# Cross-attention and FFN on one core: attention probabilities transposed by a DRAM round trip and VectorE block transposes in place of TensorE

### What does this kernel compute?

```python
x = x + xattn(ctx, layernorm(x), fs, fs, ln1_w, ln1_b, ln2_w, ln2_b, Wq, Wkv, Wout)
#   q = ln(x) @ Wq, scaled and shifted per head; k, v = split(ln(ctx) @ Wkv)
#   p = softmax(q k^T / 8) over the 64 context rows; out = (p v) @ Wout
x = x + tanh(layernorm(x) @ W @ A1 @ A2 + bias)      # all float32
```

### What does the change do?

The eight TensorE transposes of the probabilities are gone. After GpSimd normalises each half of the probabilities, SyncE's queue writes it to a DRAM scratch (256 KB a half), then reads each half back in four DMAs, in runs of 128 columns (512 bytes), so that what stands in a group of 32 partitions belongs there after a transpose of 32x32 blocks; VectorE makes those block transposes, from SBUF to SBUF, one instruction a half. The columns of M (and so of the scores, the bias and the reductions by head) are stored in another order to suit this, and the rows of N stay as they were. The hi and lo parts of the probabilities are then taken from SBUF instead of PSUM. O comes after the FFN in the slot, now with all four hi blocks of a half before its four lo blocks. The lo part of x (xT_lo) moves from VectorE to GpSimd. GpSimd's subtraction of the maximum is two instructions a half. The order of work in a slot changes on VectorE, ScalarE and GpSimd.

```diff
+    p_scratch = nc.dram_tensor("p_scratch", (2, P, INNER), F32, kind="Internal").ap()
...
+        p_moved, p_turned = sb("p_moved", INNER), sb("p_turned", INNER)
...
+            if has["scores"]:
+                for q in range(2):
+                    sp.wait_ge(s_p[q], t + 1)
+                    sp.dma_start(p_scratch[m % 2][:, q * BANK:(q + 1) * BANK], half_of(S[m % 2], q)).then_inc(s_pw[q], 16)
+                for q in range(2):
+                    sp.wait_ge(s_pw[q], 16 * t + 16)
+                    at_least(sp, s_pt[q], t)
+                    for a in range(4):
+                        src = p_scratch[m % 2].rearrange("(g r) (q a c) -> q a r g c", g=4, q=2, a=4)[q, a]
+                        dst = half_of(p_moved, q)[a * J2:(a + 1) * J2, :].rearrange("p (g c) -> p g c", g=4)
+                        sp.dma_start(dst, src).then_inc(s_pr[q], 16)
...
-            if has["attn"]:
-                if m == 1:
-                    pe.wait_ge(s_nl, t + 7)
-                for q in range(2):
-                    pe.wait_ge(s_p[q], t)
-                    at_least(pe, s_pTl[q], t - 1)
-                    turn(pe, pT_ps[q], half_of(S[(m - 1) % 2], q), s_pT[q])
-            if has["chain"] and not attn_first:
+            if has["chain"]:
                 chain()
             if has["attn"]:
                 at_least(pe, s_x2, t - 1)
+                if m == 1:
+                    pe.wait_ge(s_nl, t + 7)
             if first:
                 fold_n_pe(pe, t, range(4), lambda c: pe.wait_ge(s_sb[c], t + 1) if c < 2 else None)
-            for quarter in range(4):
+            folds = ((2, 3, 4), (5, 6, 7), (8, 9, 10, 11), (12, 13, 14, 15))
+            for q in range(2):
+                ks = range(4 * q, 4 * q + 4)
                 if has["fold_m"]:
-                    fold_m_pe(pe, t + 1, ((2, 3, 4), (5, 6, 7), (8, 9, 10, 11), (12, 13, 14, 15))[quarter],
-                              lambda c: pe.wait_ge(s_pTl[c - 2], t))
-                    if quarter == 0:
+                    fold_m_pe(pe, t + 1, folds[2 * q])
+                    if q == 0:
                         pe.wait_ge(s_bs, (t + 1) // 8 + 1)
                 if has["attn"]:
-                    q, ks = quarter // 2, (2 * quarter, 2 * quarter + 1)
                     pe.wait_ge(s_pTh[q], t)
                     for k in ks:
                         for mv in (N_hi, N_lo):
                             pe.matmul(O_ps[:], pT_hi[:, k * P:(k + 1) * P], n_cols(mv, k),
                                       start=(k == 0 and mv is N_hi), stop=False)
+                if has["fold_m"]:
+                    fold_m_pe(pe, t + 1, folds[2 * q + 1])
+                if has["attn"]:
                     pe.wait_ge(s_pTl[q], t)
                     for k in ks:
                         mm = pe.matmul(O_ps[:], pT_lo[:, k * P:(k + 1) * P], n_cols(N_hi, k), start=False, stop=(k == 7))
-                    if quarter == 3:
+                    if q == 1:
                         mm.then_inc(s_o, 1)
             if has["fold_n"]:
                 fold_n_pe(pe, t, range(4 * first, 8), lambda c: pe.wait_ge(s_sb[c], t + 1) if c < 2 else None)
-            if has["chain"] and attn_first:
-                turn_x2()
-                chain()
...
 
-            def x2T_hi_part():
+            def pT_hi_part(q):
+                at_least(act, s_o, t - 1)
+                act.wait_ge(s_pt[q], t)
+                act.copy(half_of(pT_hi, q), half_of(p_turned, q)).then_inc(s_pTh[q], 1)
+
+            if has["chain"]:
                 act.wait_ge(s_x2T, t - 1)
                 at_least(act, s_f, t - 2)
                 act.copy(x2T_hi[:], x2T_ps[:]).then_inc(s_x2Th, 1)
-
-            if has["chain"] and not attn_first:
-                x2T_hi_part()
-            if has["attn"]:
-                at_least(act, s_o, t - 1)
-                for q in range(2):
-                    act.wait_ge(s_pT[q], t)
-                    act.copy(half_of(pT_hi, q), pT_ps[q][:]).then_inc(s_pTh[q], 1)
-            if has["chain"] and attn_first:
-                x2T_hi_part()
             if has["scores"]:
                 exp(0)
-                if has["following"]:
-                    xT_split_hi(act, t + 1, (m + 1) % 2)
-                if first:
-                    fold_hi(act, t, range(6), s_n, s_nh, N_fold[2])
+            if has["attn"]:
+                pT_hi_part(0)
+            if has["following"]:
+                xT_split_hi(act, t + 1, (m + 1) % 2)
+            if first:
+                fold_hi(act, t, range(6), s_n, s_nh, N_fold[2])
+            if has["scores"]:
                 exp(1)
...
+            def inverse_sums(q):
+                hs = slice(q * H2, (q + 1) * H2)
+                dve.wait_ge(s_ex[q], t + 1)
+                dve.tensor_reduce(row_sum[m % 2][:, hs], heads(half_of(S[m % 2], q)), AX_XY, ALU.add).then_inc(s_sum[q], 1)
+                dve.wait_ge(s_sum[q], t + 1)
+                sums = row_sum[m % 2][:, hs].rearrange("p (h k) -> p h k", h=2).unsqueeze(2).to_broadcast([P, 2, 2, 4])
+                dve.reciprocal(row_inv[m % 2][:, q * H:(q + 1) * H].rearrange("p (h s k) -> p h s k", h=2, s=2),
+                               sums).then_inc(s_inv[q], 1)
+
+            def turn_p(q):
+                dve.wait_ge(s_pr[q], 64 * t)
+                blocks = half_of(p_moved, q).rearrange("p (g k j) -> p k g j", g=4, j=J2)
+                dve.transpose(half_of(p_turned, q).rearrange("p (k g r) -> p k g r", k=4, g=4), blocks).then_inc(s_pt[q], 1)
+
+            def pT_lo_part(q):
+                at_least(dve, s_o, t - 1)
+                dve.wait_ge(s_pTh[q], t)
+                dve.tensor_tensor(half_of(pT_lo, q), half_of(p_turned, q), half_of(pT_hi, q).bitcast(F32),
+                                  ALU.subtract).then_inc(s_pTl[q], 1)
 
             if has["chain"]:
                 dve.wait_ge(s_o, t - 1)
                 dve.tensor_tensor(xr[r2], O_ps[:], xr[r2], ALU.add).then_inc(s_x2, 1)
-                if attn_first:
-                    pT_lo_part()
                 dve.wait_ge(s_x2, t - 1)
                 layernorm_stats(dve, xr[r2], bn2, mv2, var2, s_bn2, s_ag2, s_var2, s_rs2, t - 2, 1.0, EPS,
                                 (lambda: read_scores(0)) if has["scores"] else None)
@@ -931,85 +936,92 @@
                 read_scores(0)
             if has["scores"]:
                 maximum(0)
+            if has["attn"]:
+                turn_p(0)
+            if has["chain"]:
+                dve.wait_ge(s_x2Th, t - 1)
+                at_least(dve, s_f, t - 2)
+                dve.tensor_tensor(x2T_lo[:], x2T_ps[:], x2T_hi[:].bitcast(F32), ALU.subtract).then_inc(s_x2Tl, 1)
             if has["scores"]:
                 read_scores(1)
-            for u, _ in ended(t, m)[:-1]:
-                add_bias(u)
-            if has["chain"] and not attn_first:
-                x2T_lo_part()
             if first:
                 fold_lo(dve, t, range(2), *N_fold)
             if has["scores"]:
                 maximum(1)
+            if first:
+                fold_lo(dve, t, range(2, 8), *N_fold)
+            if has["scores"]:
+                inverse_sums(0)
+            if has["attn"]:
+                pT_lo_part(0)
             if has["fold_m"]:
-                ln1_stats(dve, t + 1, (m + 1) % RING, pT_lo_part)
-            elif has["attn"] and not attn_first:
-                pT_lo_part()
-            if has["chain"] and attn_first:
-                x2T_lo_part()
-            if has["following"] and not has["fold_m"] and not first:
-                ln1_stats(dve, t + 1, (m + 1) % RING, lambda: xT_split_lo(dve, t + 1, (m + 1) % 2))
+                m_dve(dve, t + 1, range(2))
+            if has["attn"]:
+                turn_p(1)
+            if has["scores"]:
+                inverse_sums(1)
+            if has["fold_m"]:
+                m_dve(dve, t + 1, range(2, 4))
+            if has["following"]:
+                ln1_stats(dve, t + 1, (m + 1) % RING, (lambda: pT_lo_part(1)) if has["attn"] else None)
+            elif has["attn"]:
+                pT_lo_part(1)
+            if has["fold_m"]:
+                m_dve(dve, t + 1, range(4, 6))
             if has["fold_n"] and not first:
                 diag_lo(dve, s_vh, s_vp, t // 8)
-            if has["fold_n"] and first:
-                fold_lo(dve, t, range(2, 4), *N_fold)
-                xT_split_lo(dve, 1, 1)
-                fold_lo(dve, t, range(4, 8), *N_fold)
-                ln1_stats(dve, 1, 1)
-            if has["fold_m"]:
-                m_dve(dve, t + 1, range(2))
-            if has["scores"]:
-                for q in range(2):
-                    hs = slice(q * H2, (q + 1) * H2)
-                    dve.wait_ge(s_ex[q], t + 1)
-                    dve.tensor_reduce(row_sum[m % 2][:, hs], heads(half_of(S[m % 2], q)), AX_X, ALU.add).then_inc(s_sum[q], 1)
-                    if has["fold_m"]:
-                        m_dve(dve, t + 1, range(2 + 2 * q, 4 + 2 * q))
```

(141 more changed lines are left out.)

### What does the profiler show before the change?

How to read it: one execution, slowest core, us unless ns; L and a number is a source line. 1 busy time by engine, 2 the same in 40 slices (tenths; PEclk the granted TensorE clock), 3 DMA queues, 4 the chain that set the end, 5 groups by cost and what they waited for, 6 DMA issues and landing times.

```text
span 2287.4 us, 34308 instructions
## 1 busy us (share of the span) xinstructions
PE 2262.3 (99%) x11200; PEld 1897.5 (83%) x11200; DVE 1640.3 (72%) x3259; ACT 807.8 (35%) x1591; POOL 1045.0 (46%) x1107
## 2 busy tenths in 40 slices
PE   7999999999999999999999999999999999999998
PEld 5888888888888888888888888888888888888887
DVE  6667767777776777767677776767777676777765
ACT  3352333334233333433333343333334233332422
POOL 4334445454444445444444545444444544444443
PEclk9999999999999999999999999999999999999999
DMA  6421111111211111121111112111121211112110
GB/s 212 155 96 52 42 60 46 46 60 41 64 41 60 46 46 60 41 64 41 60 46 46 60 41 64 41 60 46 42 63 41 64 41 58 48 41 64 41 56 28
DMA packets 100331, 132.89 MB, mean 58 GB/s; under 512 B 40528, under 2 KB 40784, under 8 KB 100304
## 3 DMA queue, kind: packets, MB, share of 16 engines
q1 hardware_dynamic: 100304, 132.54, 18.0%
HBM read 90.57 MB, written 41.94 MB: 58 GB/s over the span
## 4 chain that ended last, share of the span: by engine, by line
PE 96%; DVE 1%; POOL 1%; issue 1%; ACT 0%; DMA 0%; SPq 0%; POOLq 0%; DVEq 0%; ACTq 0%
PE bank L152 35%; PE bank L821 21%; PE bank L157 18%; PE bank L825 10%; PE bank L696 7%; PE bank L610 3%; PE bank L611 1%; DMA stage_more<-aux_dram 0%; PE bank L618 0%; PE bank L617 0%; POOL area L308 0%; POOL area L310 0%; DVE area L641 0%; PE bank L452 0%; DVE Wq_lo L380 0%
## 5 line engine op out<-in xcount | busy, mean ns | idle before, releaser
L914 DVE SCALAR_TENSOR_TENSOR area<-bank,rs,area 128x512 f32<-128x512 f32 x256 | 192.2, 751 | 325.7 <-PE bank L157 323.5
L987 POOL TENSOR_TENSOR area<-area,row_max 128x512 f32<-128x512 f32 x256 | 267.7, 1046 | 314.0 <-DVE row_max L919 308.9
L152 PE MATMUL bank<-M_hi,xT_hi 128*128 128x512 f32 x1024 | 410.2, 401 | 0.2 <-issue 0.2
L821 PE MATMUL bank<-N_hi,pT_hi 128*128 128x512 f32 x1024 | 402.4, 393 | 0.6 <-ACT pT_hi L855 0.6
L152 PE MATMUL bank<-M_lo,xT_hi 128*128 128x512 f32 x1024 | 400.0, 391 | 0.0
L821 PE MATMUL bank<-N_lo,pT_hi 128*128 128x512 f32 x1024 | 398.9, 390 | 0.0
L825 PE MATMUL bank<-N_hi,pT_lo 128*128 128x512 f32 x1024 | 315.8, 390 | 0.0
L987 POOL TENSOR_TENSOR area<-area,row_inv 128x512 f32<-128x512 f32 x256 | 262.8, 1045 | 87.8 <-DVE row_inv L969 87.8
L993 POOL TENSOR_TENSOR rs<-var,minus_half 128x1 f32<-128x1 f32 x128 | 70.3, 549 | 493.1 <-DVE var L692 485.2
L157 PE MATMUL bank<-M_hi,xT_lo 128*128 128x512 f32 x1024 | 274.7, 390 | 0.0
L847 ACT CAST x2T_hi<-bank 128x512 fp32r<-128x512 f32 x128 | 75.2, 588 | 543.4 <-PE bank L696 543.4
(11 more groups left out here) (125 smaller groups left out, 4174.3 us busy)
## 6 DMA issues: line engine op xcount, KB each, us to landing
area<-x_dram SPq DMA_DIRECT2D x128, 256.0 KB, 2.6
area<-x_turned_dram SPq DMA_DIRECT2D x128, 256.0 KB, 2.8
y_dram<-area SPq DMA_DIRECT2D x128, 256.0 KB, 2.0
kv_scratch<-area SPq DMA_DIRECT2D x32, 256.0 KB, 2.4
area<-kv_scratch SPq DMA_DIRECT2D x32, 256.0 KB, 3.5
area<-wkv_dram SPq DMA_DIRECT2D x5, 512.0 KB, 4.3
area<-ctx_rows_dram SPq DMA_DIRECT2D x8, 256.0 KB, 4.5
stage_more<-wkv_dram SPq DMA_DIRECT2D x3, 512.0 KB, 3.9
```

The source lines that it names most:

```text
L152: mm = eng.matmul(ps, sh, mv, start=(n == 0), stop=False)
L821: pe.matmul(O_ps[:], pT_hi[:, k * P:(k + 1) * P], n_cols(mv, k), start=(k == 0 and mv is N_hi), stop=False)
L914: dve.scalar_tensor_tensor(out=half_of(S[m % 2], q), in0=S_ps[q][:], scalar=rs1[:, 0:1], in1=half_of(bias, q), op0=ALU.mult, op1=ALU.add). ...
L987: pool.tensor_tensor(s, s, row[m % 2][:, q * H2:(q + 1) * H2].unsqueeze(2).to_broadcast([P, H2, CTX]), op).then_inc(s_done[q], 1)
```

### How long did it take before?

| | value |
|---|---|
| time, median of 3 runs | 2289.04 us (2287.48 to 2289.51) |
| span of the profiled execution | 2287.4 us |
| TensorE (PE) busy | 2262.3 us, 99% |
| TensorE's share of the chain that ended last | 96% |
| VectorE (DVE) busy | 1640.3 us, 72% |
| ScalarE (ACT) busy | 807.8 us, 35% |
| GpSimd (POOL) busy | 1045.0 us, 46% |
| DMA queue q1 | 132.54 MB, 18.0% of 16 engines' span |
| granted clock of TensorE | full in all 40 slices (tenths: 9) |

### What happened to the run time?

Change in run time: -2.6%.

The changed kernel takes 2228.72 us (median of 4 runs, 2226.84 to 2230.14) against 2288.8 us before: a ratio of 0.9737 with a 95% interval of 0.9723 to 0.9751, so 60 us faster. The profiled execution's span fell from 2287.4 to 2224.8 us.

A forecast was written before the change was run, and what follows sets the result against it. The prediction took TensorE to bound the kernel, busy 99% of the span and 96% of the chain of waits. Sum: 2289 - 111 (transposes) + 5 (last trip) + 8 (slots folding M) = 2191 us, range 2174 to 2230.

The forecast's parts named there:

- The transposes are worth 128 x 0.87 = 111 us if no other wait takes their place: On TensorE's chain, eight transposes of the probabilities take 0.87 us a slot; without them 128 slots lose 111 us.
- The DRAM trip fits between the slots: First half back some 2.5 us into the next slot, wanted after 4.3; second at about 4.5, wanted after 8.
- the rival that the trip's latency would lengthen every slot: Trip about 4 us longer than estimated, VectorE waits, each slot grows 1 us net, to 2417 us; slower given 0.11.
- the last reciprocal: A tile's last reciprocal, 12.2 us into the slot before, should come at about 11 in the new order.
- The last tile's trip is exposed and costs 5 us: At the kernel's end, the last tile's DRAM trip is exposed and adds 5 us.
- The block transpose costs about 0.7 us on VectorE, and VectorE gets 0.7 us more a slot, net: VectorE gains two block transposes of about 0.7 us each and loses xT_lo's 0.69, against idle stretches of 2.04 and 1.51.
- The slots that fold M give back 5 to 10 us together: In the 15 slots folding M, VectorE is nearly full, so they may give back 5 to 10 us; the sum takes 8.
- GpSimd, busy 46%, has room for xT_lo: GpSimd, busy 46%, can take over xT_lo, a pass of 0.69 us that leaves VectorE; no cost in the sum.

### Why was the prediction right, and its sum 38 us too low?

The kernel is faster because eight 128x128 transposes a tile left TensorE, which bounds it. That is the main cause: the 95 plain slots (a slot is the work for one tile of 128 rows; plain ones fold neither M, made of Wq and K, nor N, made of V and Wout) went from 14.97 to 14.07 us, 86 us in all, and with eight unused transposes put back on TensorE they returned to 14.97 us and the kernel to 2321.9 us, above the 2289 of before.

- **The transposes are worth 128 x 0.87 = 111 us if no other wait takes their place.** Right in mechanism, and in the plain slots also in size: 0.90 us a slot. In 31 of the slots another wait did take their place. The direction and the range (2174 to 2230 us) held; 2228.7 us lies at the range's upper end, and the sum, 2191 us, missed: of the three terms that brought it there one was too small and two were not in the sum at all.
- **The DRAM trip fits between the slots.** Right: VectorE waited 0.6 us in the whole run for it, though it doubled the DMA traffic. Leaving it out gave 2227.2 us against 2228.7, so the rival that the trip's latency would lengthen every slot had nothing in it. (The prediction put the last reciprocal 12.2 us into the slot of before; its rows give 12.1.)
- **The last tile's trip is exposed and costs 5 us.** It cost VectorE a wait of 0.3 us. From the last tile's scores to the end the trace shows 35.3 us against 35.7, though the transposes of the last two tiles (1.8 us) went from this stretch too, so the end took back 1.4 us. That is nearly all TensorE waiting twice for 0.8 us, until VectorE had added the output product, which now ends a slot.
- **The block transpose costs about 0.7 us on VectorE, and VectorE gets 0.7 us more a slot, net.** The first is right: 0.70 us. The net is half of what came: 179 us over 128 slots is 1.4 us. Two transposes came with 1.40 us and xT_lo (the low part of x) left with 0.69, but the two low parts of the probabilities grew from 0.68 to 1.03 us each, a term the prediction put at nothing.
- **The slots that fold M give back 5 to 10 us together.** This term was off by the most. With 0.90 us less than before, each would have taken 22.5 us; they took 24.19, two of them 25.8: 28 us. The second block transpose, LayerNorm's statistics, the low part of the probabilities and the FFN's bias stand ahead of the evacuations that free TensorE's banks. Reordering VectorE's and ScalarE's work there brought the slots to 23.16 us, at the same amount of work. Shortening the block transposes by 0.83 us a slot, in the changed kernel's order, brought them to 23.80. The 0.66 us that stays over 22.5 after the reordering leads, in the trace, over GpSimd: it waits 1.90 us for LayerNorm's variance with its own part of the fold behind that. No run was made against it.
- **The slots that fold N were left out of the sum.** They should have taken 19.5 us and took 20.61: 16 us. The step that failed is "GpSimd, busy 46%, has room for xT_lo". It had the time, but its xT_lo ran beside VectorE's low part of the block-diagonal operand that the fold needs, with two inputs in SBUF, and stretched that to 2.21 us, from 1.39 in the kernel before; TensorE waited 0.8 us for it in each of the 15 slots. With xT_lo made by VectorE it took 1.38 us. With xT_lo of this slot alone on VectorE, and the slots that fold M reordered, the slots that fold N took 19.78 us and the kernel 2195.3 us, near the predicted sum.
- **The slot of tile 1 was left out as well.** It grew by 6.4 us. TensorE waited there 3.9 us for GpSimd's xT_lo, and later in it 1.2 us for a low part of the probabilities. The xT_lo stands behind both normalisations, which wait for VectorE's sums, and these stand behind all eight low parts of N. In the 10 us around the first wait the granted clock was 0.83. With xT_lo on VectorE in every slot, late in its order, TensorE still waited 3.2 us for it and the slot took 19.3 us, so giving it back to VectorE alone does not mend this; no run moved it ahead in the order.

The account on the spans, forecast -98 us (111 less 13), measured -62.6: 128 slots at 0.906 us make 116.0 instead of 111 (5.0 better); the slots that fold M took back 28.5 instead of the 8 put down (20.5 worse), those that fold N 16.4 instead of nothing, the slot of tile 1 7.3 (its 6.4 and the 0.9 it should have lost), and the end 1.4 instead of 5 (3.6 better). The 0.2 left lies ahead of the slots.

The Trainium skill, "GPSIMD Engine Reference", Specifications, says that GpSimd's SBUF interfaces are shared with VectorE, with contention for VectorE instructions that have two SBUF inputs. The trace agrees: the low part of the probabilities took 0.68 us with one input in PSUM, GpSimd's subtraction beside it; from SBUF it took 1.02 or 1.09 us beside GpSimd's work and 0.69 us where GpSimd stood idle.

### What carries over to other kernels?

Taking work off the engine that bounds a kernel pays in full only in the stages where that engine is also what ends last: go through the stages by kind, and in the fullest one follow the fixed order of the engine that takes the work over, not its mean load. Put the moved work behind what the bounding engine waits for. An engine that is half idle is not free to help if its operands come through the same memory side as its neighbour's: ask what will run beside it, and move it only where the neighbour has nothing with two SBUF inputs that someone waits for.

### What did the runs show of the hardware?

A trip of 512 KB a slot to DRAM and back, in runs of 512 bytes, landed in 2.0 us (256 KB written) and 2.1 us (64 KB read), with the DMA queue's share at 38% instead of 18%, and slowed nothing that the trace shows: without it the kernel took 2227.2 us instead of 2228.7, and the low part of the probabilities was still 1026 ns.

VectorE and GpSimd stretched each other where VectorE read two inputs from SBUF, and mostly the one that began later was the longer. GpSimd's normalisation took 1.50 us where it began during a low part of the probabilities. Where it began ahead of one it took 1.05 us, as with nothing beside it, and the low part then took 1.09 us instead of 0.69. The block transpose, with one input, took 0.70 us with the normalisation beside it throughout. The two instructions of the block-diagonal low part took 1.38, 2.21 or 2.77 us together, by what GpSimd did beside them.

Behind short waits of TensorE the granted clock sometimes fell. In one of the two slots of 25.8 us TensorE was idle 0.46 of the 2 us from 1040, and the granted clock then fell to 0.50 of full speed, that is 1.2 GHz, while it was busy throughout. The changed kernel in stretches of 2 us (busy us of each engine with instruction counts, granted clock, DMA share, GB/s):

```profile
1040.00:1042.00 2.00, 1.54 (x9) 1.25 (x10) 1.97 (x5) 1.17 (x4) 1.94 (x3) 1.00 0.51 139
1042.00:1044.00 2.00, 1.96 (x10) 1.71 (x10) 1.57 (x6) 1.10 (x4) 2.00 (x5) 0.69 0.25 63
1044.00:1046.00 2.00, 2.00 (x6) 1.52 (x6) 1.14 (x3) 0.20 (x1) 1.87 (x2) 0.50 0.00 0
1046.00:1048.00 2.00, 2.00 (x16) 1.92 (x15) 0.13 (x1) 0.81 (x3) 0.00 (x0) 0.95 0.34 131
```

The slot took 1.6 us more than the 13 others of its kind. In all 15 of them TensorE had the same two waits (0.33 to 0.34 and 0.38 to 0.40 us), and in the 13 the granted clock stayed at 1.00. Without the DRAM trip it fell in three of the 15 slots, so the trip is not what it needs; with the evacuations ahead, and both waits gone, it fell in none. Why it fell in two slots alone is open.
